# The first tile's row maxima from float32 strips, its exponentials ahead of tile 1, stacks spread over every fifth row

### What is the reference?

```python
def layernorm(x): m, v = mean(x, -1), var(x, -1); return (x - m) / sqrt(v + 1e-5)

def xattn(q, k, v, gamma):                    # q = layernorm(x), k = v = ctx; (16, 64, 256)
    qh, kh, vh = (a.reshape(16, 8, 8, 256) for a in (q, k, v))     # 8 heads of 8 rows
    sm = softmax(einsum('bhdq,bhdl->bhql', qh, kh) / sqrt(8), -1)
    return gamma * einsum('bhql,bhdl->bhdq', sm, vh).reshape(16, 64, 256)

def bit_linear(x, w):   # each row of x rounded to 8 bits by its largest |x|, w to -1, 0, 1 by mean |w|
    return einsum('bsh,oh->bso', activation_quant(x), weight_quant(w))

def ffn(x):                                   # w_gate, w_up (1024, 256), w_down (256, 1024)
    h = silu(bit_linear(x, w_gate)) * bit_linear(x, w_up)
    return bit_linear(rms_norm(h, ln_weight), w_down)

x = x + xattn(layernorm(x), ctx, ctx, gamma)
out = x + ffn(layernorm(x))
```

### What does the change do?

The context of tile 0 is multiplied by four masks, each of which keeps every fourth head's rows, and tile 0's A scores are float32 products of 32 rows of xhat with 32 rows of that masked context, two units in different row strips after each other; they no longer read the stacks. For the first 12 units a fourth PSUM bank is used. The first eight units' B scores, exponentials and output products stand together at slot 31, after all A scores of tile 0 and before tile 1. The stacks' nine rows of a head dimension now begin at every fifth row up to row 119, so that whole stacks are cleared to zero, and the maxima's rows are 120 to 122. SyncE's loads of the late x and ctx, the query stack of tile 1 and the gate weight hold 2.9 MB together. ScalarE issues the maxima's transfers of the first two tiles and the key stacks of tiles 0 and 1. The weights' loads and the late tiles' x and ctx are issued by SyncE, behind the stacks of the first tiles, and the weights' rounding, transposing and copying moves to later slots.

```diff
...
-A_ROWS, B_ROWS = 96, P
+SPREAD, A_ROWS, B_ROWS = 5, 120, P
...
-ACT_W, ACT_LATE, ACT_W_DOWN = -4, 29, 32
+SP_W, SP_LNW = (-1, 38, 39), 37
+ACT_LOAD_K, ACT_SENDS = 22, 4
...
-ACT_WS, PE_W, DVE_W, POOL_WQ, DVE_WQ = (-8, 22, 44), (3, 26, 46), (3, 26, 46), (22, 28, 54), (25, 34, 58)
-WB = {28: 0, 32: 1, 36: 2, 40: 3, 60: 4, 62: 5}
+FOUR_BANKS, JOINED = 12, 31
+CLEARS = (4, 12, 32)
+ORDER = (0, 2, 1, 3)
+ACT_WS, PE_W, DVE_W, POOL_WQ, DVE_WQ = (48, 66, 78), (51, 69, 81), (51, 69, 81), (54, 70, 86), (58, 75, 90)
+WB = {60: 0, 62: 1, 76: 2, 80: 3, 94: 4, 98: 5}
 WB_ON_DVE = (3, 5)
-POOL_INIT, DVE_STATS = 46, 45
+POOL_INIT, DVE_STATS = 48, 47
...
-    return t, i, HALF * (i // HALF) + 2 * (i % GROUP) + (i % HALF) // GROUP
+    return t, i, HALF * (i // HALF) + 2 * ORDER[i % GROUP] + (i % HALF) // GROUP
+def b_units(m):
+    if m == JOINED:
+        return range(HALF)
+    b = (m - 1) // 2 - LAG
+    return (b,) if m % 2 and HALF <= b < N else ()
+def pv_groups(m):
+    if m == JOINED:
+        return (0, 1)
+    g, last = divmod((m - 1) // 2 - LAG - PV_LAG + 1, GROUP)
+    return (g - 1,) if m % 2 and last == 0 and 2 <= g - 1 < N // GROUP else ()
...
+        in_strip = sb("in_strip", [P, BH])
+        mask = sb("mask", [P, GROUP])
+        masked = w_sb[:, 2, 0:GROUP * L].rearrange("p (j l) -> p j l", j=GROUP)
+        xhat0 = w_sb[:, 2, GROUP * L:(GROUP + 1) * L]
...
+            return xhat[:, t % 2, :] if t else xhat0
+        def a_bank(n):
+            return psB[1] if n < FOUR_BANKS and n % 4 == 3 else psA[n % 4 if n < FOUR_BANKS else n % A_BANKS]
+        def mask_ctx(eng, j):
+            return eng.tensor_scalar(masked[:, j, :], c_sb[:, 0, :], mask[:, j:j + 1], 0.0, ALU.mult, ALU.add)
+        def send_rows(eng, k):
+            t, half = divmod(k, 2)
+            eng.wait_ge(s_mtsb, k + 1)
+            eng.dma_start(q_stack[A_ROWS:A_ROWS + PARTS, t % NBUF, half * HALF:(half + 1) * HALF, :]
+                          .rearrange("c b (q l) -> c (b q) l", q=QT), mt[:, k % 2, :]).then_inc(s_mrow[half], DMA)
...
+        def clear_rows(eng, t, *stacks):
+            for stack in stacks:
+                eng.memset(stack[:, t].rearrange("p b l -> p (b l)").bitcast(F32), 0.0).then_inc(s_clear, 1)
...
-                eng.dma_start(k_stack[REP * c:REP * (c + 1), t % NBUF].rearrange("p b l -> p (b l)"),
+                eng.dma_start(k_stack[c:A_ROWS:SPREAD, t % NBUF].rearrange("p b l -> p (b l)"),
...
-                eng.dma_start(q_stack[REP * c:REP * (c + 1), t % NBUF].rearrange("p b l -> p (b l)"),
+                eng.dma_start(q_stack[c:A_ROWS:SPREAD, t % NBUF].rearrange("p b l -> p (b l)"),
...
         @block.sync
         def _(sp):
             for t in range(EARLY):
-                sp.dma_start(c_sb[:, t, :], ctx_rows[t]).then_inc(s_c[t], DMA)
+                if t:
+                    sp.dma_start(c_sb[:, t, :], ctx_rows[t]).then_inc(s_c[t], DMA)
                 sp.dma_start(x_sb[:, t, :], x_rows[t]).then_inc(s_x[t], DMA)
-            for c in range(PARTS):
-                sp.wait_ge((s_p1, s_p2, s_p3)[c], 2)
-                store(sp, 0, 1, c)
-            sp.wait_ge(s_qst[0], PARTS * DMA)
-            sp.wait_ge(s_clear, 2)
-            load_first(sp, 1, 0)
-            load_first(sp, 1, 1)
+            for t in range(2):
+                for c in range(PARTS):
+                    sp.wait_ge((s_p1, s_p2, s_p3)[c], 2 * t + 2)
+                    store(sp, t, 1, c)
+                if t == 0:
+                    load_q(sp, 0)
             sp.wait_ge(s_rows, 1)
             load_ones(sp, 0)
+            load_q(sp, 1)
+            load_ones(sp, 1)
+            sp.dma_start(x_sb[:, EARLY:T, :], x_rows[EARLY:T].rearrange("g p l -> p g l")).then_inc(s_x[EARLY], DMA)
+            sp.dma_start(c_sb[:, EARLY:T, :], ctx_rows[EARLY:T].rearrange("g p l -> p g l")).then_inc(s_c[EARLY], DMA)
             for m in range(2 * FIRST, 2 * LAST):
                 n = m // 2
                 k = half_at(m, ACT_M)
-                if k is not None:
-                    t, half = divmod(k, 2)
-                    sp.wait_ge(s_mtsb, k + 1)
-                    sp.dma_start(q_stack[A_ROWS:A_ROWS + PARTS, t % NBUF, half * HALF:(half + 1) * HALF, :]
-                                 .rearrange("c b (q l) -> c (b q) l", q=QT), mt[:, k % 2, :]).then_inc(s_mrow[half], DMA)
+                if k is not None and k >= ACT_SENDS:
+                    send_rows(sp, k)
...
+                if m in SP_W:
+                    k = SP_W.index(m)
+                    if k == 2:
+                        sp.wait_ge(s_a, BH)
+                    load_w(sp, k)
...
-                if not after and 0 <= n < N:
+                if not after and 0 <= n < BH and n % 2 == 0:
+                    if n == 0:
+                        pe.wait_ge(s_xhat, 1)
+                        pe.wait_ge(s_masked, 1)
+                    elif n < HALF:
+                        pe.wait_ge(s_masked2, n // 2)
+                    if n >= 4:
+                        pe.wait_ge(s_red, n - 2 if n + 1 < BH - 1 else n - 1)
+                    for qt in range(QT):
+                        for u in (n, n + 1):
+                            bh = unit(u)[2]
+                            rows = slice(bh // GROUP * GROUP * DH, (bh // GROUP + 1) * GROUP * DH)
+                            mm = pe.matmul(a_bank(u)[:, qt * L:(qt + 1) * L], xhat0[rows, qt * P:(qt + 1) * P],
+                                           masked[rows, bh % GROUP, :], start=True, stop=True)
+                            if qt == QT - 1:
+                                mm.then_inc(s_a, 1)
+                if not after and BH <= n < N:
                     t, i, bh = unit(n)
-                    if n == 0:
-                        pe.wait_ge(s_first, 2 * PARTS * DMA)
-                    elif i == (0 if t else HALF):
+                    if i == 0:
                         pe.wait_ge(s_stack[t % NBUF], 2 * PARTS * DMA * (t // NBUF + 1))
                     if n >= A_BANKS:
...
+                for b in b_units(m):
                     t, i, bh = unit(b)
+                    if b == 0:
+                        pe.wait_ge(s_stack[0], 2 * PARTS * DMA)
                     if i % HALF == 0:
                         pe.wait_ge(s_mrow[i // HALF], DMA * (t + 1))
...
-                                           probs[:, (GROUP * g + j) % RING, lt * L:(lt + 1) * L],
...
                             pe.wait_ge(s_aT, u + 1)
-                            pe.wait_ge(s_wT, len(WB) - len(WB_ON_DVE))
-                            pe.wait_ge(s_wTd, len(WB_ON_DVE))
+                            pe.wait_ge(*w_copied(2))
+                            pe.wait_ge(*w_copied(3))
...
                 if u is not None:
+                    pe.wait_ge(*w_copied(4))
+                    pe.wait_ge(*w_copied(5))
...
+            act.dma_start(c_sb[:, 0, :], ctx_rows[0]).then_inc(s_c[0], DMA)
             act.wait_ge(s_c[0], DMA)
             act.activation(k_parts[:, 0, 0, :], c_sb[:, 0, :], ACT.Copy).then_inc(s_p1, 1)
             act.wait_ge(s_p1, 1)
             store(act, 0, 0, 0)
-            load_w(act, 0)
...
-                act.wait_ge(s_kst[c][0], DMA)
-            act.wait_ge(s_clear, 1)
-            load_first(act, 0, 0)
-            load_first(act, 0, 1)
+            act.wait_ge(s_c[1], DMA)
+            act.activation(k_parts[:, 1, 0, :], c_sb[:, 1, :], ACT.Copy).then_inc(s_p1, 1)
+            act.wait_ge(s_p1, 3)
+            store(act, 1, 0, 0)
+            load_k(act, 0)
+            act.wait_ge(s_xhat, 2)
+            act.activation(q_parts[:, 1, 0, :], xhat[:, 1, :], ACT.Copy).then_inc(s_p1, 1)
+            act.wait_ge(s_r1, 3)
+            act.activation(k_parts[:, 1, 1, :], rest[:, 0, :], ACT.Copy).then_inc(s_p2, 1)
+            act.wait_ge(s_p2, 3)
+            store(act, 1, 0, 1)
+            act.wait_ge(s_r1, 4)
+            act.activation(q_parts[:, 1, 1, :], rest[:, 1, :], ACT.Copy).then_inc(s_p2, 1)
+            act.wait_ge(s_p3, 3)
...
+                if m == ACT_LOAD_K:
+                    load_k(act, 1)
...
+                    if k < ACT_SENDS:
+                        send_rows(act, k)
...
-            dve.memset(k_stack[P // 2:P, 0].rearrange("p b l -> p (b l)").bitcast(F32), 0.0).then_inc(s_clear, 1)
+            clear_rows(dve, 0, k_stack)
+            dve.wait_ge(s_ident, 1)
+            link(dve.tensor_reduce(in_strip[:, :], ident[:, :].rearrange("p (s d) -> p s d", d=DH), AX.X, ALU.max))
+            dve.tensor_reduce(mask[:, :], in_strip[:, :].rearrange("p (s j) -> p j s", j=GROUP), AX.X,
+                              ALU.max).then_inc(s_mask, 1)
             dve.wait_ge(s_x[0], DMA)
             link(dve.bn_stats(stats[:, 0, :], x_sb[:, 0, :]))
             dve.bn_aggr(mv[:, 0, :], stats[:, 0, :]).then_inc(s_xvar, 1)
             first_rest(dve, 0, 0)
+            dve.wait_ge(s_mask, 1)
+            dve.wait_ge(s_c[0], DMA)
+            mask_ctx(dve, 0).then_inc(s_masked, 1)
```

(152 more changed lines are left out.)

2 lines of the change are left out of this document (removed).

### Where does the old version spend its time?

How to read it: one execution, slowest core, us unless ns; L and a number is a source line. 1 busy time by engine, 2 the same in 40 slices (tenths; PEclk the granted TensorE clock), 3 DMA queues, 4 the chain that set the end, 5 groups by cost and what they waited for, 6 DMA issues and landing times.

```text
span 214.6 us, 4307 instructions
## 1 busy us (share of the span) xinstructions
PE 156.9 (73%) x1374; PEld 89.9 (42%) x1382; DVE 158.1 (74%) x288; ACT 134.6 (63%) x270; POOL 114.7 (53%) x290
## 2 busy tenths in 40 slices
PE   0004750964969698989898898989989987863773
PEld 0002330742636335555464555546545644522422
DVE  5779970774578769978987997898899894255282
ACT  3115251657656658688778868878787885961432
POOL 4039263305722646685865867586267367357250
PEclk9999999995899969999999999999999999997699
DMA  5856775598530731163053216315400000000000
GB/s 159 257 128 165 242 137 121 193 311 161 107 80 22 153 89 37 54 153 96 26 152 96 80 57 151 75 48 157 94 0 5 22 7 5 26 0 3 24 0 24
DMA packets 15707, 19.95 MB, mean 93 GB/s; under 512 B 2597, under 2 KB 14005, under 8 KB 14677
## 3 DMA queue, kind: packets, MB, share of 16 engines
q1 hardware_dynamic: 11397, 14.43, 28.0%
q10 hardware_dynamic: 4288, 5.24, 7.7%
HBM read 15.20 MB, written 4.19 MB: 90 GB/s over the span
## 4 chain that ended last, share of the span: by engine, by line
PE 26%; POOL 26%; DMA 15%; issue 13%; DVE 10%; ACT 5%; ACTq 2%; POOLq 0%; DVEq 0%
PE psO L480 6%; POOL hw L323 5%; DMA q_stack<-mt 5%; PE psA L450 5%; PE psB L464 5%; DMA w_sb<-in_L_ffn_w_down_dram 5%; POOL hq L1034 4%; DVE mneg L779 3%; DMA k_stack<-k_scratch 3%; PE psG L549 2%; PE psG L586 2%; DVE h L869 2%; DMA k_scratch<-k_parts 2%; POOL hrms L1017 2%; DVE gu L858 2%
## 5 line engine op out<-in xcount | busy, mean ns | idle before, releaser
L779 DVE TENSOR_REDUCE mneg<-psA 128x2 f32<-128x512 f32 x128 | 82.1, 677 | 17.1 <-PE psA L450 16.7
L620 ACT ACTIVATE probs<-psB 128x512 f32<-128x512 f32 x128 | 73.1, 596 | 22.1 <-PE psB L464 21.5
L450 PE MATMUL psA<-k_stack,q_stack 96*128 96x256 bf16 x256 | 52.9, 296 | 19.5 <-DMA k_stack<-k_scratch 19.0
L464 PE MATMUL psB<-q_stack,k_stack 128*128 128x256 bf16 x256 | 50.1, 280 | 9.1 <-DMA q_stack<-mt 7.1
L450 PEld LDWEIGHTS psA<-k_stack,q_stack 96*128 96x128 bf16 x256 | 22.7, 104 | 34.9 <-issue 26.8
L480 PE MATMUL psO<-probs,vt 128*32 128x256 f32 x512 | 36.0, 401 | 1.0 <-ACT probs L620 1.0
L464 PEld LDWEIGHTS psB<-q_stack,k_stack 128*128 128x128 bf16 x256 | 22.7, 100 | 22.1 <-DMA q_stack<-mt 7.6
L323 POOL TENSOR_TENSOR hw<-h,lnw 128x512 f32<-128x512 f32 x15 | 19.1, 1276 | 21.0 <-DVE h L869 12.9
L480 PEld LDWEIGHTS psO<-probs,vt 128*32 128x32 f32 x512 | 13.7, 112 | 14.2 <-issue 7.4
L858 DVE SCALAR_TENSOR_TENSOR gu<-th,psG 128x512 f32<-128x512 f32 x15 | 10.3, 687 | 9.3 <-ACT th L690 9.3
L690 ACT ACTIVATE th<-psG,tscale 128x512 f32<-128x512 f32 x15 | 10.3, 688 | 7.6 <-PE psG L549 7.5
(11 more groups left out here) (138 smaller groups left out, 256.6 us busy)
## 6 DMA issues: line engine op xcount, KB each, us to landing
k_stack<-k_scratch SPq DMA_DIRECT2D x21, 192.0 KB
q_stack<-q_scratch SPq DMA_DIRECT2D x21, 192.0 KB
q_scratch<-q_parts SPq DMA_DIRECT2D x24, 64.0 KB, 2.5
k_scratch<-k_parts SPq DMA_DIRECT2D x21, 64.0 KB, 2.1
w_sb<-in_L_ffn_w_gate_dram ACTq DMA_DIRECT2D x1, 1024.0 KB, 6.2
w_sb<-in_L_ffn_w_up_dram ACTq DMA_DIRECT2D x1, 1024.0 KB, 5.5
w_sb<-in_L_ffn_w_down_dram ACTq DMA_DIRECT2D x1, 1024.0 KB, 9.7
out_dram<-y_sb SPq DMA_DIRECT2D x8, 128.0 KB, 1.9
```

The lines of the kernel that those rows point to most:

```text
L450: mm = pe.matmul(psA[n % A_BANKS][:, qt * L:(qt + 1) * L], q_stack[0:A_ROWS, t % NBUF, bh, qt * P:(qt + 1) * P], k_stack[0:A_ROWS, t % NBU ...
L464: mm = pe.matmul(psB[b % 2][:, lt * L:(lt + 1) * L], k_stack[:, t % NBUF, bh, lt * P:(lt + 1) * P], q_stack[:, t % NBUF, bh, :], start=Tru ...
L620: act.activation(probs[:, b % RING, :], psB[b % 2][:, :], ACT.Exp, scale=SCALE).then_inc(s_exp, 1)
L779: dve.tensor_reduce(mneg[:, k % MBUF, QT * (bh % HALF):QT * (bh % HALF + 1)], psA[n % A_BANKS][:, :].rearrange("p (q l) -> p q l", q=QT), ...
```

### What were the times without the change?

| what | us |
|---|---|
| median of 3 runs (lowest to highest) | 216.76 (216.07 to 219.4) |
| profiled execution: its own time, its span | 216.4, 214.6 |
| xhat of tile 0 made | 5.11 + 0.41 |
| first A scores on TensorE | 19.04 |
| first B scores on TensorE | 37.45 |
| ScalarE's sum of a weight (without its read) | 1.89 to 1.91 |
| ScalarE's copy of a transposed weight block, GpSimd's pass over a weight | 1.02, 1.97 |
| from tile 0's eighth maximum to the issue of the maxima's transfer | 24.98 to 26.91 |
| busy: TensorE matmul, VectorE, ScalarE, GpSimd | 156.9, 158.1, 134.6, 114.7 |
| gate products of the later tiles, first pieces in the chain | 98.68, 117.42, 136.15, 154.10, 172.06 |

### Did it help?

The kernel now needs 3.2% more time.

The kernel with the change takes 223.57 us (median; 221.44 to 224.41) against 216.44 before: ratio 1.032, 95% interval 1.022 to 1.042. It is slower by about 7 us, where 206 us were forecast.

A forecast was written before the change was run, and what follows sets the result against it. TensorE issues in program order, so a late operand at tile 0 was taken to delay all later tiles. From 216.8 us, minus 16 at unit 23, plus 5 for the weights: about 206 us, range 200.5 to 211.5.

The forecast's parts named there:

- the first tile: Tile 0: maxima need no stack, B scores start near 23 us, output products follow by 30, unit 23 at about 36.
- the lead of 16 us at unit 23: End of tile 0's units: unit 23 comes at about 36 us against 52.05, a gain of 16 us.
- I give back 3 before the first gate product: Weights' preparation behind unit 23: two more sums and copies, some 6 us, partly in idle time, cost 3 us.
- the old wait taken as pure loss: Tile 0: the maxima's old 10.50 us way into the stack falls away, within the 16 us gain at unit 23.
- the transfer behind bulk loads: Tile 0's maxima transfer, allowed 3 to 4 us on ScalarE's queue, with the bulk loads in another.
- the strongest way to no gain: Maxima's transfer still queues behind 2.9 MB of bulk, as before 10 us, and packed weights stall ScalarE: about 214 us.
- the down weight inside the first feed-forward stage: First feed-forward stage: the down weight's GpSimd pass and copies inside it cost 2 us more.
- The later tiles stay as they are: Tiles after the first feed-forward stage: no change in their time.
- where the prediction had 5: Late weights' preparation, before the first gate product and in the first feed-forward stage: 5 us added in the sum.

### Why was the prediction wrong?

**The main cause.** The change moves the preparation of the three weights (sum, rounding, limiting, transposing, copying) from early slots into slots 48 to 98, and that costs more than the faster first tile brings. In the old kernel the late slots alone made it 12 us slower (228.74 us, ratio 1.057, interval 1.047 to 1.067). In the new kernel, with the first tile as changed but the weights loaded and prepared early, the time was 213.43 us (ratio 0.984, interval 0.975 to 0.993), against 1.032 for the whole change: late weights cost about 10 us there too. In the old kernel with the late slots the outputs of units 12 to 15 still came 1.1 us early (61.44 against 62.53) and the first gate product 9.0 us late (85.02 against 75.98). The loss lies between the two, where the chain holds the weights' sums, passes and copies and no transfer. The faster first tile is worth 3.4 us with early weights (1 to 0.984) and 5.5 with late ones (1.057 to 1.032).

**Right: the first tile.** The prediction had the first B scores near 23 us, the output products done by 30 and unit 23 at about 36. In the trace the B scores start at 24.19, the products end at 31.8, and unit 23's A scores run at 37.62, each 1 to 2 us late.

**Mis-sized: the lead of 16 us at unit 23.** It set unit 23 against 52.05 us, where the old kernel has the output product of the slot behind it; unit 23's own A scores ran at 47.85 there, so they lead by 10.2 us. The B scores behind them lead by 13.4 (38.04 against 51.46), as the old TensorE stood 2.8 us in between for the down weight's sum.

**Wrong step: "I give back 3 before the first gate product".** This was the term for two more sums on ScalarE and two more copies, counted as some 6 us, partly in idle time. Measured, the lead of 13.4 us behind unit 23 has become a lag of 4.3 at the first gate product (80.26 against 75.98): 17.7 us are given back. Two parts were shown. With sums, rounding and limiting run over 128 of 2048 columns, and everything else kept, the time fell by 4.1% of the old kernel's, about 9 us. With the up and down weights' loads held until tile 1's first maxima had landed, it fell by 1.9%, about 4 us, and that transfer took 2.3 us instead of 8.25. Both together took 6.2%, to 209.78 us, so these are separate costs. With both, the first gate product came at 70.92 us: 9.3 of the 17.7 us are back, and the other 8.4 were not taken apart.

The term was counted as busy time of one engine. But a weight goes through a chain of ScalarE, TensorE, VectorE, GpSimd, VectorE, TensorE and a copy again, each step in a fixed slot of an engine's order. TensorE stood 4.3 us for the sums and 4.4 for the limited weights between 31 and 84 us, against 2.8 and 1.5 in the old kernel between 38 and 80, and it had no other work that it was allowed to begin. A place can count more than the length: the first sum stands on ScalarE behind the split of tile 3's xhat, which comes after the late tiles' statistics. With both edits above that sum took 0.4 us, and TensorE still stood 4.5 us for it.

**Wrong step: the old wait taken as pure loss.** The forecast subtracted 16 us for the lead at unit 23 as if the wait for tile 0's maxima held nothing else. In the old timeline a sum of 1.91 us on ScalarE, two GpSimd passes of 1.97, a limiting of 1.23 and a copy of 1.02 ran between 27 and 33 us, while the maxima's transfer (26.91 to 37.41) was on its way. The change takes that time away and moves the passes to slots where they stand in the chain. That there is no other room for them is argued from the timelines, not shown: with the weights loaded and prepared early in the new kernel, TensorE stood only 0.9 us for a limited weight between 31 and 90 us. There the lead went to a transfer, as the second half's maxima took 9.56 us and TensorE stood 8.2 for them.

**Half right: the transfer behind bulk loads.** The prediction allowed tile 0's transfers 3 to 4 us and named a transfer that still queues behind bulk as the strongest way to no gain. Tile 0's were short (the second half's were issued at 33.05 us and TensorE's wait for them ended at 37.33), but tile 1's first transfer, issued from ScalarE's queue at 45.90 us, took 8.25 with 2 MB of weights issued at 43.93 and 44.41 on SyncE's. The Trainium skill's "DMA: Bandwidth & Descriptors", section "Issuing engines are not separate DMA queues", says that DMAs run on the same 16 DMA engines and interleave whichever engine started them; the trace agrees, with 8.25 us beside the bulk and 2.3 without. The risk was priced at one transfer and seen only in tile 0.

**Mis-sized: the down weight inside the first feed-forward stage.** It was put at 2 us. The stage took 21.6 us against 18.7, so 2.9.

**The later tiles stay as they are** held: 18.8 us a stage from tile 1 on. The last 1.7 us of the loss in the profiled execution (a lag of 6.3 at tile 1 and 8.0 at the end) fall mostly in the last stages, where the granted clock was 0.69 from 200 to 222 us against 0.92 from 200 to 214 before.

**Open.** From 68 to 80 us the kernel after had a granted clock of 0.51, that is the lower of the two levels, while TensorE was busy 9.56 of 12 us; pairs of B scores took 0.43 us there and 0.22 us at the full clock. TensorE had waited 2.9 us for a limited weight just before. With the loads held, the same low level lay at 40 to 50 us (0.52), where TensorE was busy 5.72 of 10 us. So the stretch moves with the schedule, but how much of the 9 and 4 us above is clock was not separated. An estimate from the mean granted clocks of the profiled executions (0.960 in the old kernel, 0.945 with the late slots alone, 0.914 in the kernel after, 0.942 with early weights) gives 17, 25, 38 and 25 us at the lower level. Work done at half the clock would take half the time at the full one, so the clock can hold up to 4 of the 12 us that the late slots cost the old kernel, and up to 7 of the 10 between late and early weights in the new one. Between the old and the new kernel it could hold as much as the whole loss of 7. What brings the longer stretch at the lower level is not shown.

### What carries over to other kernels?

Before a long wait is booked as a gain, list what other engines do inside it: that work needs a new place, and if it goes to a busy stage it can cost its whole chain through several engines, and the waits of whatever stands before it there, instead of its busy time. Price every moved piece by running the old kernel with that move alone; here that one run showed 12 us where the prediction had 5. A small transfer that something waits for is to be kept apart in time from bulk, not only in another queue.

### What was not expected of the hardware?

A transfer of the maxima (12 KB) took 2.3 us with the weights' loads held back, 8.25 beside them, and 9.56 and 10.50 elsewhere. And issuing on SyncE, which does nothing else here, can itself take long: with the late x and ctx and the gate weight just issued, one store of the kernel after took 5.33 us to issue, against some 0.6 for its neighbours (its timeline):

```profile
25.14 5.33 SPq L343 DMA_DIRECT2D k_scratch<-k_parts  x1
...
30.51 0.59 SPq L343 DMA_DIRECT2D q_scratch<-q_parts  x1
```

This delayed tile 2's stores, and the loads that stand behind them in SyncE's order. That the loads just issued held it is a guess from their order; what it cost at the end was not measured.
